# Edge stage of a graph layer: transposes of two tiles issued together, a third PSUM bank for them, and a norm one step sooner

## The diff under test

TensorE issues the transposes of tiles `k+2` and `k+3` together in every even step, and none in the odd ones. They go to three PSUM banks in turn, the third being one of those that only the node stage used, so tile `k`'s transposes wait for the scan of tile `k-3` and no longer for that of `k-2`. ScalarE normalizes tile `k+4` in step `k` in place of `k+3`: in even steps after the rounding of the sums, in odd ones after the scaling and before the rounding.

```diff
+        ps_t = [ps_h[0], ps_h[1], ps_c[:, :, :].rearrange("p c n -> p (c n)")[:, 0:F]]
...
             e_norm(0, 2)
+            e_norm(0, 3)
             e_sqrt(0, 2)
             def edge_step(it, k):
-                e_norm(it, k + 3)
                 if not (is_first(it) and k == 0):
                     e_scale(it, k - 1)
+                if k % 2 == 1:
+                    e_norm(it, k + 4)
                 e_high(it, k + 2)
                 if k % 2 == 1:
                     e_sqrt(it, (k + 5) // 2)
+                else:
+                    e_norm(it, k + 4)
...
                 scanned = nc.vector.tensor_tensor_scan(
-                    agg[:, k % 3, c, :], goes_on[:, k % 2, :], ps_h[k % 2][:, c * P:(c + 1) * P],
+                    agg[:, k % 3, c, :], goes_on[:, k % 2, :], ps_t[k % 3][:, c * P:(c + 1) * P],
...
             def e_turn(it, k):
...
-                early = is_first(it) and k < 2
+                early = is_first(it) and k < 3
                 it, k = later((it, k), EB, 0)
 
                 pe.wait_ge(e_h, it * EB + k + 1)
                 if not early:
 
-                    pe.wait_ge(e_agg, it * EB + (k - 2 + 1))
+                    pe.wait_ge(e_agg, it * EB + (k - 3 + 1))
                 for c in range(FC):
-                    last = nc.tensor.transpose(ps_h[k % 2][:, c * P:(c + 1) * P], he[:, k % 3, c * P:(c + 1) * P], ident[:, :])
+                    last = nc.tensor.transpose(ps_t[k % 3][:, c * P:(c + 1) * P], he[:, k % 3, c * P:(c + 1) * P], ident[:, :])
                 last.then_inc(e_turned, 1)
...
             def edge_step(it, k):
-                if not (is_first(it) and k == 0):
+                if k % 2 == 0 and not (is_first(it) and k == 0):
                     e_turn(it, k + 2)
+                    e_turn(it, k + 3)
...
                 if is_first(it) and k == 0:
                     e_turn(0, 2)
+                    e_turn(0, 3)
```

## The computation

```python
h = jnp.maximum(_layernorm(x, axis=-1), 0.0)              # x: 50000 x 512
msgs = h[src]                                             # 12500 edges, dst sorted
summed = jax.ops.segment_sum(msgs, dst, num_segments=50000)
deg = jax.ops.segment_sum(jnp.ones_like(dst), dst, num_segments=50000)
neighbor_mean = summed / jnp.maximum(deg, 1.0)[:, None]
message = jnp.concatenate([h, neighbor_mean], axis=-1)
out = x + relu(jnp.einsum('of,nf->no', w, message))       # w: 512 x 1024
```

## The kernel as it stood

| | |
|---|---|
| time, median of 3 runs | 1522.1 us (1521.43 to 1523.04) |
| profiled execution | 1525.36 us, its span 1523.5 us |
| busy over the span | PE 97%, DVE 88%, POOL 76%, ACT 60% |
| TensorE clock granted, whole span | 0.994 |

### Profiler output for the unedited kernel

The page is one execution under the profiler, slowest core; times in us unless marked ns, Lnnn a source line. Parts: engine busy times, 40 slices in busy tenths (PEclk is TensorE's granted clock), DMA queues, the critical chain, the costliest instruction groups (busy, mean ns, idle before and its releaser), DMA issues.

```text
span 1523.5 us, 29435 instructions
## 1 busy us (share of the span) xinstructions
PE 1472.6 (97%) x6660; PEld 1174.5 (77%) x6660; DVE 1341.1 (88%) x3199; ACT 909.1 (60%) x1786; POOL 1159.4 (76%) x1221
## 2 busy tenths in 40 slices
PE   3999999998999999999999999999999999999997
PEld 2788888877888787787777777777777777777785
DVE  5999999987888888888888888888888888888885
ACT  2666666655665566566566566656656656655663
POOL 6777777733787887787888778788888888788886
PEclk9999999999999999999999999999999999999999
DMA  5676776683878877787887887778788788788773
GB/s 143 179 186 186 185 184 179 183 288 133 285 280 286 294 281 286 288 292 278 287 296 275 288 290 284 286 281 297 284 287 291 281 287 291 276 290 292 286 270 129
DMA packets 116510, 390.95 MB, mean 257 GB/s; under 512 B 34848, under 2 KB 35268, under 8 KB 116232
## 3 DMA queue, kind: packets, MB, share of 16 engines
q1 hardware_dynamic: 74056, 341.59, 62.2%
q0 software_dynamic: 42432, 49.12, 13.7%
HBM read 341.71 MB, written 128.39 MB: 309 GB/s over the span
## 4 chain that ended last, share of the span: by engine, by line
issue 28%; PE 27%; ACT 20%; DVE 18%; DMA 3%; DVEq 3%; ACTq 0%; POOL 0%; POOLq 0%; SPq 0%
ACT h_hi L633 11%; PE ps_a L1176 6%; PE ps_a L1177 6%; PE ps_a L1179 6%; DVE a_out L1116 6%; ACT n_turn L598 5%; PE ps_h L1212 2%; PE ps_h L1176 2%; PE ps_h L1179 2%; PE ps_h L1177 2%; ACT n_turn L602 2%; ACT n_sum L600 2%; DVE ps_a L902 1%; DVE n_small L898 1%; DVE ps_a L880 1%
## 5 line engine op out<-in xcount | busy, mean ns | idle before, releaser
L554 POOL TENSOR_TENSOR d_all<-d_all,a_out 128x512 f32<-128x512 f32 x391 | 504.8, 1291 | 159.7 <-ACT a_out L723 142.5
L723 ACT ACTIVATE a_out<-a_out,n_small 128x512 f32<-128x512 f32 x391 | 281.5, 720 | 442.7 <-DVE a_out L1116 442.7
L543 POOL DMA_INDIRECT xe<-edge_rows,node_idx x391 | 397.1, 1016 | 67.7 <-issue 33.0
L1176 PE MATMUL ps_h<-w_hi,h_hi 128*128 128x512 f32 x1044 | 424.5, 407 | 0.0
L1177 PE MATMUL ps_h<-w_lo,h_hi 128*128 128x512 f32 x1044 | 412.9, 395 | 0.0
L936 DVE SCALAR_TENSOR_TENSOR h_lo<-ps_c,h_hi 128x1536 fp32r<-128x1536 f32 x131 | 228.9, 1748 | 68.5 <-ACT h_hi L633 68.5
L1179 PE MATMUL ps_h<-w_hi,h_lo 128*128 128x512 f32 x1044 | 286.5, 396 | 0.0
L1179 PEld LDWEIGHTS ps_h<-w_hi,h_lo 128*128 128x128 f32 x1044 | 196.4, 188 | 48.7
L925 DVE TENSOR_TENSOR ps_c<-x_turned,ps_m 128x1536 f32<-128x1536 f32 x131 | 228.7, 1745 | 2.0 <-issue 2.0
L1177 PEld LDWEIGHTS ps_h<-w_lo,h_hi 128*128 128x128 f32 x1044 | 197.0, 189 | 42.3
L1176 PEld LDWEIGHTS ps_h<-w_hi,h_hi 128*128 128x128 f32 x1044 | 196.8, 188 | 41.1
(11 more groups left out here) (102 smaller groups left out, 1981.0 us busy)
## 6 DMA issues: line engine op xcount, KB each, us to landing
d_all<-x SPq DMA_DIRECT2D x130, 768.0 KB, 4.5
x_turned<-xt SPq DMA_DIRECT2D x130, 768.0 KB
out<-d_all SPq DMA_DIRECT2D x130, 768.0 KB, 3.7
edge_rows<-a_out SPq DMA_DIRECT2D x98, 256.0 KB, 3.9
xe<-edge_rows,node_idx POOLq DMA_INDIRECT x391, 2.8
d_all<-sorted_dst SPq DMA_DIRECT2D x16, 384.0 KB, 4.9
w_rows<-wt SPq DMA_DIRECT2D x2, 1024.0 KB, 14.4
xe<-x,edge_idx POOLq DMA_INDIRECT x98, 4.8
```

What stands on the lines that cost most here:

```text
L543: pool.indirect_dma_start(gathered[0:rows, r, :], None, a_dram, bass.IndirectOffsetOnAxis(node_idx[0:rows, (k // U) % 3, k % U:k % U + 1], 0),
L554: nc.gpsimd.tensor_tensor(place, place, y[0:rows, n_place(k), :], ALU.add).then_inc(n_added, 1)
L723: nc.scalar.activation(y[0:rows, n_place(k), :], y[0:rows, n_place(k), :], ACT.Relu, scale=n_small[0:rows, (k // U) % 3, 4, k % U:k % U + ...
L1176: nc.tensor.matmul(ps[0:rows, :], hi[:, c, 0:rows], w_hi[:, w0 + c, :], start=(c == 0), stop=False)
```

## Measured

New time over old: 1.0016, so close to no change.

| | before | after |
|---|---|---|
| median of 19 runs each | 1523.04 us (1520.55 to 1525.15) | 1525.34 us (1524.55 to 1527.73) |
| ratio | | 1.0016, 95% interval 1.001 to 1.0022 |
| profiled execution, span | 1525.36 us, 1523.5 us | 1525.34 us, 1523.5 us |

The change makes the kernel slower by 2.4 us (1.5 to 3.4). The two profiled spans are equal by chance: the profiled execution of the kernel before lies above all 19 timed runs of it, and has TensorE at half its clock for some 6 us near 335 us (granted clock 0.50 from 334 to 338 us, 1.00 after). So the spans are not compared here, only single stretches.

What follows compares the result with a forecast made beforehand. The prediction took TensorE, busy throughout the edge stage, as the bound: 0.0 us saved per pair, VectorE's 0.13 us of slack off the path, perhaps a microsecond either way in the first tiles. It forecast 1522.0 us, range 1518.8 to 1524.8.

Steps and rivals of the forecast that it cites:

- The price of the transposes: TensorE, edge stage: 0.108 us per transpose, nothing for a switch, eight together 0.87 us, so 0.0 us saved per pair.
- The way to slower that the prediction named: ScalarE, odd steps: norm between scaling and rounding holds VectorE 0.2 us a pair; 3 us, 1525.3 us; slower had chance 0.15.
- Sum: 0 in the steady stage, perhaps a microsecond either way in the first tiles: Edge stage total: no change in steady tiles, perhaps a microsecond either way in the first; node stage untouched.
- The term of the first tiles: First tiles of the edge stage: perhaps a microsecond, faster or slower.

## Looking back

### Why the prediction was wrong

**Outright: the loss comes from the new place of ScalarE's norm, at the two ends of the edge stage, and the joined transposes have at most a small part in it.** A kernel with the norm moved and the third bank, but no pairs at all, has a ratio of 1.0011 (1.0002 to 1.002) to the kernel before; the kernel before with nothing but the third bank has 0.9994 (0.9985 to 1.0003). The changed kernel has 1.0016, 2.4 us. The two intervals touch, so it is the traces that carry the argument: about 1.1 us arise in the first tiles, 0.6 behind the last late store of the stage, and 0.26 between, of which only the last comes with the pairs. That is 2.0 us, but it isn't the whole account. A stretch of some 18 us near the stage's end, in which ScalarE waits for stores, was 1.64 us shorter in the changed kernel's profile than in that of the kernel before, and what makes up for that in the measured 2.4 us isn't shown. Without pairs the account closes: with all stretches up to the stage's last scaling the loss is 1.68 us by the traces, 1.7 (0.3 to 3.0) measured.

**The price of the transposes: right.** The prediction reasoned that a switch between products and transposes costs nothing, 0.108 us for each transpose, and that eight would cost 0.87 us. They measured 3.67 - 2.80 = 0.87 us. The lag between tiles 11 and 87 grew by 0.26 us with pairs and by 0.00 without: 0.007 us a pair that the prediction didn't have.

**The steady stage has no loss from the norm: right.** The way to slower that the prediction named was the norm between ScalarE's scaling and its rounding, worth 3 us over 45 steady pairs. With the norm moved and no pairs the lag on the kernel before was 0.64 us at tile 11 and 0.64 at tile 87. The same order costs at the end of the stage, behind a late store; the loss in the first tiles has another form, in the even steps. That this way's 1525.3 us is the measured time is luck.

**The failed step: "Sum: 0 in the steady stage, perhaps a microsecond either way in the first tiles".** The term of the first tiles was mis-sized, not worked out from rows and left without a sign: it measured 1.1 us of loss. The end of the stage, 0.57, was not in the sum at all.

- First tiles: VectorE sets the pace there, since it also has the weights' rest to compute: before, it was busy for all of 40 to 60 us (20.00 us), after for 19.19. In the even steps the norm (0.80 us) now stands ahead of ScalarE's rounding of the weights, so VectorE waited 0.40 and 0.41 us for it. VectorE's own stretch, from the first to the last of four pieces of the weights' rest, tells it best: 11.48 to 11.50 us in the three kernels with the old order of the first six steps, 12.44 to 12.48 in the four with the norm ahead of the weights' rounding, pairs or not. The pairs have no part in it. With the rounding put back ahead of the norm the waits were gone and the stretch was 11.80, so 0.68 of the 0.98 us went; which of the other reorderings makes the last 0.3 us was not tried. Counted from the gather that opens the first tiles, tile 11 came 0.42 us sooner in that kernel, and 0.84 with the whole first six steps in the old order and its turns single. TensorE is full from there on, and the lag was still there at tile 87.
- End: the stores are late (9.1 us from issue to landing in the median of 315 to 345 us in the kernel before, 4.2 from 200 to 230), and a scaling waits for one (3.13 us before, 2.57 after). What stands behind that scaling on ScalarE is then on the path. Before it was the rounding, and VectorE's low part began 338.04 - 336.81 = 1.23 us after the scaling; after it is the norm, and 339.27 - 337.33 = 1.94. In all six kernels with the moved norm the stretch from that scaling to the stage's last one is 22.42 to 22.44 us, in the two without it 21.87 and 21.90. No run restores the order there alone.

**TensorE's clock was a false trail.** Behind its wait of 2.04 us in the first tiles the changed kernel runs at 1.2 GHz for a while (granted clock 0.50 from 41 to 43 us, 1.00 before). The Trainium skill, "TensorE: Matmul & The Clock Gate", Part 1, gives 1.2 GHz as the clock of an idle array; the trace agrees. But the kernel with the third bank alone had a wait of 2.3 us and the same mean clock, 0.90 from 33 to 50 us, and lost nothing: VectorE set the pace there.

**The range** (1518.8 to 1524.8) was centred well for the steady stage, but left 2.7 us upwards for everything that wasn't costed; 1525.34 lies 0.5 us above it. It was counted from 1522.1, the median of three runs, where 19 have 1523.04: the loss of 2.4 us alone, on the prediction's own base, would be 1524.5 and within the range. What stays open: the sum of the traces and the measured ratios agree only within intervals of about 1 us, the stretch of the late stores is in no sum, and with the first six steps as before the kernel lost 1.7 us (0.3 to 3.0) where the traces give 1.1.

### What to carry to other kernels

Moving one instruction on an engine that has room costs nothing in the steady stage, and can still cost at its ends: look at what now stands behind it in the queue in the first steps (one-time work that another engine waits for) and behind a wait for a store. Where a full engine follows, a lag of the first tiles stays (1.90 us at tile 11, still 2.16 at tile 87), so cost those tiles from their own rows. And before adding up such pieces, measure the stretches between them too. Find out whether joining work on an engine saves anything from places in the trace where different numbers of it stand between the same two instructions.

### What the runs showed of the hardware

TensorE took no time to switch between fp32r products of 512 columns and transposes of 128: 4, 7 and 8 transposes cost 0.43, 0.76 and 0.87 us, though one alone is listed with a duration of 0.27. And the same gather (tile 6, issued between 29.74 and 31.02 us) was used 4.4 to 5.4 us after its issue, differently from profile to profile. With the issue itself, that moved the start of the first tiles' work on it by up to 1.73 us, more than any edit to the first six steps did.
